# A decoder on eight cores: where and in how many pieces GpSimd zeroes the padded context keys

### What does this kernel compute?

```python
def _L0_attn_ref(x, Wqkv, bqkv, Wout, bout, gamma, beta):     # NUM_HEADS = 16, E = 16
    qkv = x @ Wqkv.T + bqkv
    q, k, v = jnp.split(qkv, 3, axis=-1)
...
    q = (jax.nn.elu(q) + 1.0 + FEAT_EPS) / jnp.sqrt(jnp.asarray(E, q.dtype))
    k = jax.nn.elu(k) + 1.0 + FEAT_EPS
    kv_cumsum = jnp.cumsum(jnp.einsum('blhe,blhf->blhef', k, v), axis=1)
    k_cumsum = jnp.cumsum(k, axis=1)
    num = jnp.einsum('blhe,blhef->blhf', q, kv_cumsum)
    den = jnp.einsum('blhe,blhe->blh', q, k_cumsum)[..., None] + FEAT_EPS
    out = (num / den).reshape(B, L, D) @ Wout.T + bout
    return layernorm(out) * gamma + beta

def _L0_xattn_ref(q, k, v):                                    # HEADS = 16, k = v = ctx_1024
    weight = jnp.einsum('bthc,bshc->bhts', q * scale, k * scale)
    weight = jax.nn.softmax(weight, axis=-1)
    return jnp.einsum('bhts,bshc->bthc', weight, v).reshape(bs, n_ctx, width)

x = x + _L0_attn_ref(_layernorm(x, axis=-1), ...)
x = x + _L0_xattn_ref(_layernorm(x, axis=-1), ctx_1024, ctx_1024)
x = x + _L0_ffn_ref(...)      # mixture of experts
x = x + _L1_attn_ref(...)
x = x + _L1_xattn_ref(ctx_1024, _layernorm(x, axis=-1), ...)
x = x + _L1_ffn_ref(...)
```

### Which lines change?

GpSimd waits until VectorE has normalised all four tiles before it sets the two tiles of values. It zeroes `km` in eight pieces, one for each slot, and only once VectorE has written its half of all masked queries (`qm_done[0]`); each of the eight DMAs waits for its own piece. The small loads of the experts are issued ahead of these DMAs, and the waits for the loads stand in a method of their own behind them.

```diff
--- before.py
+++ after.py
@@ -300,11 +300,12 @@
             sp.dma_start(to[:], line.broadcast_to([P, D])).then_inc(small_loaded, 16)
         sp.dma_start(cx[:], dram["ctx"]).then_inc(cx_loaded, 16)
         ahead.load_weights(sp)
-        sp.wait_ge(km_zeroed, 1)
+        ahead.load_small(sp)
         for a in range(NT):
             r = slice(a * H0E, (a + 1) * H0E)
+            sp.wait_ge(km_zeroed, a + 1)
             sp.dma_start(km[r, :, a, :], dram["ctx_t"][r].rearrange("p c b t -> p c (b t)")).then_inc(km_loaded, 16)
-        ahead.load_small(sp)
+        ahead.loaded(sp)
 
     def gpsimd(pool):
         pool.memset(k.ident[:], 0.0).then_inc(zeroed, 1)
@@ -318,15 +319,18 @@
                            pattern=[[1, P]], channel_multiplier=-1).then_inc(mask_done, 1)
         pool.memset(one[:], 1.0).then_inc(ones_set, 1)
         ln.reciprocal_root(pool)
+        pool.wait_ge(xn_done, NB)
         pool.memset(v1[:], 1.0).then_inc(ones_set, 1)
         pool.memset(v2[:], 1.0).then_inc(ones_set, 1)
-        pool.memset(km[:], 0.0).then_inc(km_zeroed, 1)
         ahead.constants(pool)
         pool.wait_ge(ones_set, 3)
         pool.wait_ge(cx_loaded, 16)
         for b in range(NB):
             pool.tensor_tensor(v2[:, b, :, 0:H0E], heads(cx[:, b, :]), one[:].unsqueeze(2).broadcast_to([P, H0, H0E]),
                                ALU.mult).then_inc(v2_done, 1)
+        pool.wait_ge(qm_done[0], NG)
+        for a in range(NT):
+            pool.memset(km[:, :, a, :], 0.0).then_inc(km_zeroed, 1)
         for i in range(END + 1):
             for b in due(i, Y_STATS):
                 ln_y.root(pool, b)
@@ -686,6 +690,8 @@
         sp.dma_start(self.gb[0:NE, :], dram["L0_ffn_gate_b"]).then_inc(self.small_loaded, 16)
         sp.dma_start(self.b3[0:NE + NSH, :], dram["moe_b3"]).then_inc(self.small_loaded, 16)
         sp.dma_start(self.b12[:], dram["moe_b12"]).then_inc(self.small_loaded, 16)
+
+    def loaded(self, sp):
         sp.wait_ge(self.small_loaded, 16 * 4)
         sp.wait_ge(self.raw_loaded, 16 * 5)
```

### What did one profiled run look like?

One profiled execution on the slowest core, in us unless ns is written; L12 is line 12 of the kernel. 1 busy time (PEld: TensorE's weight loads), 2 busy tenths in 40 slices (PEclk: granted clock), 3 DMA queues, 4 the chain that ended last, 5 costly groups with the idle time before them and its releaser, 6 DMA issues.

```text
span 495.1 us, 6276 instructions; the slowest of 8 cores (485.0 to 495.1 us)
## 1 busy us (share of the span) xinstructions
PE 441.3 (89%) x2220; PEld 348.6 (70%) x2220; DVE 337.2 (68%) x641; ACT 223.8 (45%) x352; POOL 102.6 (21%) x111
## 2 busy tenths in 40 slices
PE   1599999996888999999999997799989799999674
PEld 0466777784776777877787786577889577999333
DVE  6794489862878745764666546757796977767693
ACT  2291015533683633654554340456353563645271
POOL 6500021110332412422331242501020500000000
PEclk9995699985999999999999998899999989999976
DMA  7900000002342224234430103400010600000001
GB/s 188 279 5 0 0 1 2 1 1 85 91 165 85 86 85 170 86 116 139 130 122 3 42 2 89 177 2 0 2 44 1 254 1 1 2 0 1 0 0 44
DMA packets 11170, 31.01 MB, mean 63 GB/s; under 512 B 2426, under 2 KB 3844, under 8 KB 10756
## 3 DMA queue, kind: packets, MB, share of 16 engines
q1 hardware_dynamic: 11140, 30.62, 19.3%
HBM read 30.09 MB, written 0.52 MB: 62 GB/s over the span
## 4 chain that ended last, share of the span: by engine, by line
PE 53%; DVE 14%; issue 4%; ACT 4%; POOL 0%; POOLq 0%; DVEq 0%; ACTq 0%
PE c_p L109 7%; PE c_p L110 6%; PE c_p L111 6%; PE c_po L111 3%; PE c_po L110 3%; PE c_po L109 3%; PE e_sc L1805 2%; PE d_pj L109 2%; PE d_pj L110 2%; PE d_pj L111 2%; PE e_pj L109 2%; PE e_pj L111 2%; PE e_pj L110 2%; PE e_po L1834 2%; DVE d_xn L166 1%
## 5 line engine op out<-in xcount | busy, mean ns | idle before, releaser
L863 POOL TENSOR_TENSOR c_g_lo<-c_g,c_g_hi 128x512 fp32r<-128x512 f32 x40 | 52.5, 1312 | 129.0 <-ACT c_g_hi L877 129.0
L885 ACT ACTIVATE c_s<-c_p,ca_b 128x512 f32<-128x512 f32 x40 | 27.5, 688 | 68.4 <-PE c_p L111 68.4
L957 DVE TENSOR_TENSOR c_s<-c_s,c_pw 128x512 f32<-128x512 f32 x32 | 21.8, 682 | 38.1 <-ACT c_s L885 37.2
L109 PE MATMUL c_p<-ca_x_hi,c_w_hi 128*128 128x512 f32 x80 | 31.9, 399 | 2.9 <-DVE c_g L961 2.9
L961 DVE SCALAR_TENSOR_TENSOR c_g<-c_p,ca_b,c_s 128x512 f32<-128x512 f32 x40 | 30.0, 751 | 4.0
L109 PE MATMUL c_p<-ca_x_hi,ca_w_hi 128*128 128x512 f32 x80 | 32.5, 407 | 0.0
L110 PE MATMUL c_p<-ca_x_lo,ca_w_hi 128*128 128x512 f32 x80 | 32.0, 400 | 0.0
L877 ACT ACTIVATE c_g_hi<-c_g 128x512 fp32r<-128x512 f32 x40 | 25.0, 625 | 15.1 <-DVE c_g L961 15.1
L111 PE MATMUL c_p<-ca_x_hi,ca_w_lo 128*128 128x512 f32 x80 | 31.8, 398 | 0.0
L111 PE MATMUL c_p<-ca_x_hi,c_w_lo 128*128 128x512 f32 x80 | 31.2, 390 | 0.0
L110 PE MATMUL c_p<-ca_x_lo,c_w_hi 128*128 128x512 f32 x80 | 31.1, 389 | 0.0
(11 more groups left out here) (387 smaller groups left out, 1155.8 us busy)
## 6 DMA issues: line engine op xcount, KB each, us to landing
ca_raw<-in_moe_w SPq DMA_DIRECT2D x30, 512.0 KB, 4.1
ca_raw<-in_attn_w SPq DMA_DIRECT2D x8, 512.0 KB, 4.6
es_wall<-in_L_xattn_Wkv SPq DMA_DIRECT2D x1, 1024.0 KB, 7.3
fw_w_raw<-in_L_ffn_w_gate SPq DMA_DIRECT2D x1, 1024.0 KB, 4.8
fw_w_raw<-in_L_ffn_w_up SPq DMA_DIRECT2D x1, 1024.0 KB, 6.9
fr_w_raw<-in_L_ffn_w_down SPq DMA_DIRECT2D x1, 1024.0 KB, 8.9
res<-in_x SPq DMA_DIRECT2D x2, 256.0 KB, 3.3
ab_w_raw<-in_L_attn_Wqkv SPq DMA_DIRECT2D x1, 512.0 KB, 6.5
```

What stands on the lines that cost most here:

```text
L109: e.matmul(out, w_hi, x_hi, start=first, stop=False)
L863: pool.tensor_tensor(g_lo[e % 2][:, h, :], g[h % 2][:], g_hi[e % 2][:, h, :].bitcast(F32), ALU.subtract).then_inc(glo_done, 1)
L885: act.activation(s1[h % 2][:], p1[h % 2][:], ACT.Silu, bias=b12[:, e, h:h + 1]).then_inc(silu_done, 1)
L957: dve.tensor_tensor(s1[h % 2][:], s1[h % 2][:], weight, ALU.mult).then_inc(sw_done, 1)
```

### What were the times without the change?

| | before |
|---|---|
| median of 3 runs | 495.82 us (495.73 to 497.39) |
| the profiled execution: span of its slowest core (4) | 495.1 us |
| spans of cores 0, 5, 6 | 485.1, 485.0, 486.5 us, granted clock 0.966, 0.966, 0.957 |
| spans of cores 1, 2, 3, 4, 7 | 493.9, 495.0, 493.5, 495.1, 493.5 us, granted clock 0.941 to 0.949 |
| TensorE, VectorE, ScalarE, GpSimd busy on core 4 | 441.3, 337.2, 223.8, 102.6 us |
| GpSimd's memset of `km` | 1 x 7.06 us (128 x 8192 fp32) |

### What happened to the run time?

New time over old: 0.9866, so faster.

| | before | after |
|---|---|---|
| median of 4 runs | 495.77 us (495.02 to 497.39) | 490.49 us (489.44 to 495.87) |
| ratio, after to before | | 0.9866, 95% interval 0.9828 to 0.9905 |
| span of the slowest core in the profile | 495.1 us (core 4) | 487.8 us (core 5) |
| median of the eight spans in the profile | 493.5 us | 480.3 us |

In microseconds the ratio is 4.7 to 8.5 us of 495.8.

What follows compares the result with a forecast made beforehand. VectorE, and behind it TensorE, was taken to bound the first 20 us; projections starting 7.3 us earlier gave 495.8 - 7.3 = 488.5 us, range 480 to 491.5.

Steps and rivals of the forecast that it cites:

- The main cause: First norm: VectorE's last two tiles, 9.01 us, are held out of shared memory by GpSimd's 7.06 us memset of context keys.
- The sum of the start: First projections: weights' rounding done at 9.29 plus 2.07 gives 11.36, so start near 11.4 instead of 18.70, 7.3 us earlier.
- Nothing in between waits for more: After the projections' start: no added waiting, so the 7.3 us gain should be carried to the end.
- The keys at the late place: Eight memsets, about 0.9 us each, behind the masked queries: keys land near 40 us, read after first attention, cost nothing.
- Carried to the end: Whole kernel: the 7.3 us gain reaches the end, 495.8 - 7.3 = 488.5 us.
- the clock: 36 to 60 us: some core expected to keep the slow stretch; if none, near 479; a second stretch makes about 498.5.

### Why was the prediction right, and where its steps missed?

**The main cause holds and was shown.** In the kernel before, GpSimd's one 7.06 us memset of the context keys held VectorE's last normalisation for about 6.7 us: it took 7.09 us, against 0.41 after the change. The one ahead of it took 2.00, held by GpSimd's two 1.00 us memsets of the values' tiles. The two took 9.01 us together, against 0.74. With nothing changed but that GpSimd waits until the rows are normalised, the same long memset directly behind them, the projections started at 11.36 us in the mean of eight cores, against 18.63 before and 11.35 after the whole change. In that kernel a tensor_scalar on 8 columns took 4.55 us and ended with the memset (17.59 and 17.57), while two subtractions of 512 columns beside it took 1.28 us, their usual length. So it is the kind of VectorE's operation that decides, not its size, and the memset's length sets how long it waits. The prediction's reading, that the normalisation is kept out of the memory while GpSimd sets its long tiles, was right for this kind of operation; it did not tell the kinds apart. It also put the whole wait to the memset of the keys. With the wait ahead of the values' memsets left out, the projections started at 12.20, so these two have 0.85 us of the 7.28.

This is what the Trainium skill states in "SBUF — State Buffer", section "Who interferes with whom": VectorE in a mode that uses two ports, which a tensor_scalar can enter, contends with GpSimd for a shared pair, and whoever comes first keeps it for the whole instruction, whereas an operation with two tensors from SBUF meets only GpSimd instructions that read SBUF. The traces agree on both: before the change the same subtraction of the weights' low part took 0.67 us beside short memsets and up to 1.71 us on core 4 beside GpSimd's multiplication, which reads SBUF:

```profile
16.33 0.67 DVE L399 TENSOR_TENSOR ab_w_lo<-ab_w_raw,ab_w_hi 128x512 fp32r<-128x512 f32 x1
...
17.36 1.77 POOL L328 TENSOR_TENSOR ab_v<-ab_y,ab_one 128x256 f32<-128x256 f32 x3
...
18.56 1.71 DVE L399 TENSOR_TENSOR ab_w_lo<-ab_w_raw,ab_w_hi 128x512 fp32r<-128x512 f32 x1
```

**The sum of the start held.** The prediction had the projections at 11.4 instead of 18.7, 7.3 us earlier; the mean moved by 7.28. The terms behind it, normalisation done near 8.2 (measured 8.01 in the mean), then the weights' rounding of 1.06 us and three subtractions of 0.64 to 0.69, came as said. The sum took the weights' rounding to begin at 8.23, core 4's value before; the mean after was 8.30. On the slowest core the weights landed later (rounding begins at 9.57), and there the start was 12.61: the gain of a core now hangs on its DMA.

**"Nothing in between waits for more" missed.** The prediction carried the 7.3 us from the projections' start to the end whole. The first scores start 6.84 us earlier in the mean (28.95 to 22.11), not 7.28, and the first product with the values 6.32 (33.93 to 27.61).

The loss up to the scores is TensorE's own. On all eight cores, in both kernels, it is busy without a gap from the first projection to the first score. Its matmuls of 512 columns first take 0.63 us, later 0.39 to 0.40, and the shorter ones come 4.0 us behind the first projection before (mean of eight cores) and 4.9 after. That stretch is 0.9 us longer at the slow rate, and projections and scores lie 0.45 us further apart. Why it is longer, no run shows.

The loss behind the scores is mostly VectorE's. GpSimd's copy of the context values waits for its DMA, and now runs beside VectorE's features and masked queries instead of beside the low part of the weights. The timeline of core 4 after the change:

```profile
17.07 1.11 DVE L427 SCALAR_TENSOR_TENSOR ab_rr<-ab_ee,ab_rr 128x512 f32<-128x512 f32 x1 [1.24 <-ACT ab_rr L365]
17.59 2.46 POOL L329 TENSOR_TENSOR ab_v<-ab_y,ab_one 128x256 f32<-128x256 f32 x3
...
18.21 0.73 DVE L437 TENSOR_SCALAR ab_kt<-ab_rr 128x512 f32<-128x512 f32 x1
...
18.86 2.92 DVE L440 TENSOR_SCALAR ab_qm<-ab_rr,ab_of_head 128x256 f32<-128x256 f32 x8
```

The feature takes 1.11 us instead of 0.69, the keys 0.73 instead of 0.43, the eight masked queries 2.92 instead of 2.19: 1.45 us of VectorE's time. Four cores (0, 3, 4, 6) have the keys stretched to 0.73, and on them the first product with the values starts 5.54 to 7.09 us after the first scores. On the other four (1, 2, 5, 7), where the multiplication meets little or nothing, it is 4.73 to 4.98, as before the change (4.96 to 5.00). Core 4's 7.09 also holds 3.5 us at a granted clock of 0.50.

**The keys at the late place cost nothing, as said.** The prediction had them land near 40 us; on core 5 the last DMA is issued at 34.0 and lands 2.4 us later, at 36.4, and their first reader starts at 62.8. Even as one piece of 6.93 us at that place, the memset stretched none of VectorE's operations beside it: the additions of the values took 0.42 us and the masks 0.69, and both have PSUM or two tensors as their source.

**Carried to the end.** Forecast 488.5 us, measured 490.49. The forecast gain was 7.3 us; by the ratio it is 6.6, interval 4.7 to 8.5, which can't tell 7.3 from the 6.3 us at the first product with the values. From the first matmul of the second block to the end of the program took 377.6 us on core 4 before and 376.8 us on core 5 after: the rest of the kernel didn't change. The prediction named the clock as what it couldn't place, and expected some core to keep the 20 us at half clock. Some did: three cores instead of five. It costs some 9 us in the first block (117.5 against 108.4 before, 110.5 against 100.9 after), and as the slowest core has it in both kernels, the slowest cores of the two profiles differ by 7.3 us while the median cores differ by 13.2. That 13.2 is partly luck of the one profiled execution before: in seven other runs of that kernel the median core took 487.7 to 493.7 us, 489.2 in the mean, and in the four runs after the change 480.2 to 482.1, 481.1 in the mean, 8.1 us less. Whether the earlier start makes the stretch rarer is open: each kernel has one profiled execution with its clock in time.

**A clock level it did not expect.** After the change the granted clock is 0.81 on all eight cores for a part of 20 to 37 us, and before it is 1.00 from 24 to 36. What this costs is not shown: core 1, which has it as long as any (15 us, 21 to 36), is the first to start the second block, at 99.87 us. The last section has the rows.

### What carries over to other kernels?

When a short VectorE tensor_scalar shows a duration many times that of its twins, look for a GpSimd instruction that ends at about the same moment. Order GpSimd's filling behind that operation, beside reductions, operations from PSUM or ones with two tensors; where order can't be had, cut it in pieces, which by itself brought 5.9 of the 7.3 us to the projections' start. Then look at what GpSimd now meets instead, above all its instructions that read SBUF. Judge such a change by the mean of an early milestone over all cores, since the slowest of eight may hang on a clock stretch that is longer than the gain.

### What did the runs show of the hardware that was not expected?

A granted clock of 0.81 between 20 and 37 us. Before the change all eight cores stand at 1.00 from 24 to 36 us, and none shows 0.81 anywhere in its span. After it cores 0 to 3 stand at 0.81 from about 22 us, two of them (1 and 3) until 36, and cores 4 to 7 for 3 to 5 us. Windows of core 4 before, then of core 1 after:

```profile
28.00:36.00 8.00, 7.07 (x30) 3.82 (x30) 7.85 (x21) 8.00 (x17) 0.00 (x0) 1.00 0.00 1
```

```profile
28.00:36.00 8.00, 8.00 (x42) 5.88 (x41) 5.81 (x9) 2.02 (x3) 3.80 (x5) 0.81 0.21 56
```

The kernel before with the memset cut into pieces, the kernel before with GpSimd's wait for the normalised rows, and the kernel after without that wait show 0.81 there too, on all cores. In the kernel after with the zeroing in one piece, cores 0 and 1 show it and cores 2 and 3 do not; windows of its core 0, then of its core 2:

```profile
20.00:28.00 8.00, 7.65 (x35) 4.39 (x33) 7.96 (x24) 8.00 (x17) 2.37 (x1) 0.85 0.31 97
```

```profile
20.00:28.00 8.00, 7.28 (x35) 4.34 (x33) 7.96 (x25) 7.91 (x16) 1.46 (x2) 1.00 0.48 164
```

The Trainium skill, "TensorE: Matmul & The Clock Gate", section "Seeing it yourself", gives a limiter that takes a whole die to 13/16 (0.81) once three of its cores run dense matmuls. The level agrees. That all cores of a die have it at once, this case neither confirms nor refutes: in the kernel with the zeroing in one piece, cores 2 and 3 show it at 113 to 128 us instead, but each core's times count from its own start, and how the starts lie to each other no trace here shows. Why the kernel before had none of it in its profiled execution, no run here shows.

VectorE doesn't get its turn after every memset. In the kernel before, the third normalisation took 2.00 us and so waited for both 1.00 us memsets of the values; between the second of them and the long one it got in. Core 4 before, the third normalisation and then all four (shortest, median and longest in ns, first and last start in us):

```profile
7.40 2.00 DVE L166 TENSOR_SCALAR ab_xn<-res,ab_ln_mv,ab_ln_rstd 128x256 f32<-128x256 f32 x1 [0.27 <-POOL ab_ln_rstd L155]
...
L166 DVE TENSOR_SCALAR ab_xn<-res,ab_ln_mv,ab_ln_rstd x4: 407/1204/7086, 6.4 to 9.3; 128x256 f32<-128x256 f32 x4
```

With the memset cut into eight pieces at its old place, it got in after the first piece (1.11 us for the last normalisation, 0.41 alone).
